# A GRU by repeated scans: two of seven turns without new reset gates, the addition of x on VectorE, and the squares of both streams in one operation

**Profiler page.** The page is one execution under the profiler, slowest core; times in us unless marked ns, Lnnn a source line. Parts: engine busy times, 40 slices in busy tenths (PEclk is TensorE's granted clock), DMA queues, the critical chain, the costliest instruction groups (busy, mean ns, idle before and its releaser), DMA issues. The chain is left out here.

```text
span 2273.4 us, 45335 instructions
## 1 busy us (share of the span) xinstructions
PE 2010.8 (88%) x18247; PEld 1699.2 (75%) x18247; DVE 1258.0 (55%) x2046; ACT 1000.8 (44%) x1836; POOL 229.0 (10%) x278
## 2 busy tenths in 40 slices
PE   7698999999988999569889968888888888888887
PEld 3377888888877888457667758888888888888886
DVE  2622332233345555345454437777777777777777
ACT  1210111011134555413233237777777777777776
POOL 0005710000001111222112000000000000000000
PEclk9799999999999999879999979999999999999999
DMA  9588720011134444455546421111111111111111
GB/s 324 195 364 315 281 92 16 39 55 55 55 93 156 151 153 154 152 191 185 204 146 206 148 93 39 52 49 47 47 51 51 51 51 51 51 51 51 51 51 60
DMA packets 126731, 262.85 MB, mean 116 GB/s; under 512 B 26421, under 2 KB 59445, under 8 KB 118090
## 3 DMA queue, kind: packets, MB, share of 16 engines
q1 hardware_dynamic: 108106, 201.14, 25.5%
q0 software_dynamic: 18560, 60.83, 7.5%
HBM read 144.49 MB, written 117.44 MB: 115 GB/s over the span
## 5 line engine op out<-in xcount | busy, mean ns | idle before, releaser
L1145 PE MATMUL gate_b<-steps_b,u_hi 128*128 128x128 f16 x4608 | 286.4, 220 | 59.9 <-DVE steps_b L1416 55.4
L1145 PEld LDWEIGHTS gate_b<-steps_b,u_hi 128*128 128x128 f16 x4608 | 258.4, 98 | 87.2 <-DVE steps_b L1416 69.2
L1355 DVE TENSOR_TENSOR_SCAN h_b<-keep_b,gain_b 128x520 f32<-128x520 f32 (+1 forms) x224 | 278.2, 1242 | 16.8 <-DVE gain_b L1393 2.9
L600 DVE TENSOR_TENSOR plain<-plain,factor_s 128x512 f32<-128x512 f32 x64 | 44.0, 688 | 376.3 <-PE factor_s L527 344.2
L564 ACT ACTIVATE plain<-up_s 128x512 f32<-128x512 f32 x64 | 38.3, 599 | 454.4 <-PE up_s L527 454.4
L1145 PE MATMUL gate_b<-h_b,u_hi 128*128 128x128 f16 x3072 | 195.9, 220 | 17.8 <-DVE h_b L1355 15.7
L1145 PEld LDWEIGHTS gate_b<-h_b,u_hi 128*128 128x128 f16 x3072 | 178.4, 97 | 29.9 <-DVE h_b L1355 26.9
L1278 ACT ACTIVATE cand_b<-gate_b 128x512 f32<-128x512 f32 (+1 forms) x224 | 134.2, 599 | 135.6 <-PE gate_b L1145 135.6
L1264 ACT ACTIVATE r_b<-gate_b 128x512 f16<-128x512 f32 (+1 forms) x224 | 133.8, 597 | 78.8 <-PE gate_b L1145 76.8
L903 PE MATMUL in_bank<-in_x_hi,w_hi 128*128 128x512 f32 x384 | 160.0, 417 | 3.2 <-DVE in_x_lo L1003 3.2
L904 PE MATMUL in_bank<-in_x_lo,w_hi 128*128 128x512 f32 x384 | 157.2, 409 | 0.0
(11 more groups left out here) (224 smaller groups left out, 4385.1 us busy)
## 6 DMA issues: line engine op xcount, KB each, us to landing
share_in_b<-input_shares SPq DMA_DIRECT2D x34, 768.0 KB, 5.3
input_shares<-in_shares SPq DMA_DIRECT2D x24, 1024.0 KB, 4.0
x_sorted<-nothing_s SPq DMA_DIRECT2D x1, 18432.0 KB, 48.0
rt_x_in<-x_sorted SPq DMA_DIRECT2D x72, 256.0 KB, 2.6
routed_rows<-rt_rows POOLq DMA_DIRECT2D x72, 256.0 KB, 2.4
plain<-x_t SPq DMA_DIRECT2D x17, 1024.0 KB, 6.7
x_rows<-in_x_dram SPq DMA_DIRECT2D x10, 1024.0 KB, 8.5
x_t<-x_cols SPq DMA_DIRECT2D x8, 1024.0 KB, 10.6
```

Of the source, the lines that this page charges most:

```text
L1145: ins = nc.tensor.matmul(to[:, m, :], weights[:, k, m * P:(m + 1) * P], columns[:, k, :], start=False, stop=m == KD - 1 and k == KD - 1, s ...
L1355: return nc.vector.tensor_tensor_scan(flat(to), flat(keep), flat(gain), 0.0, ALU.mult, ALU.add)
```

**Timings so far.**

| | us |
|---|---|
| three runs | 2274.29, 2276.7, 2277.91 |
| median | 2276.7 |
| profiled execution, its own time | 2275.21 |
| its span, first to last instruction | 2273.4 |
| TensorE busy | 2010.8 (88%) |
| VectorE busy | 1258.0 (55%) |
| ScalarE busy | 1000.8 (44%) |
| GpSimd busy | 229.0 (10%) |

**Task.**

```
z = sigmoid(xzt + h @ U_z + vz)
r = sigmoid(xrt + h @ U_r + vr)
hh = tanh(xht + r * h @ U + vh)
h_new = (1.0 - z) * h + z * hh
```

**Modification.** In turns 1 and 6 no reset gate is computed: the groups of matmuls for it, ScalarE's sigmoids and the seeds for turn 1 go, and the candidate uses the gate of the turn before. In turn 6 the step of r*h is r times the step of h, one operation. VectorE does these products right after each stream's scan of the turn before (`reset_states(b, k + 1)`). VectorE adds x in turn 0 of the next chunk, behind its first products, and GpSimd has nothing left. The last change is computed in turn 2 instead of 1. `steps`, `change`, `square` hold both streams in one tensor, so that ScalarE sums the squares of both in one operation (its limit is doubled): of turn 4 at the end of turn 6, of turn 5 at the end of turn 0 of the next chunk, of turn 6 at the end of turn 4 there, and of the last change at the end of its turn 5.

```diff
+RESETS = (0, 2, 3, 4, 5)
-BOUNDS = [KD * CH * x * x for x in [2e-3] * FINE + [1e-6]]
+BOUNDS = [B * KD * CH * x * x for x in [2e-3] * FINE + [1e-6]]
...
+        resets = lambda c, k: c * len(RESETS) + sum(t <= k for t in RESETS)
...
+                    reset_next = ahead and (k + 1) % TURNS in RESETS
...
+                    if k in RESETS:
...
+                    else:
+                        if reset_next:
+                            seed(0, R)
+                        total(0, Z, z_sum)
+                        if k < EXACT:
+                            seed(1, C, 0)
+                        total(0, C, c_sum)
+                        if reset_next:
+                            seed(1, R)
+                        total(1, Z, z_sum)
+                        if ahead:
+                            seed(0, Z)
+                        total(1, C, c_sum)
...
-                    reset_gate(0)
+                    if k in RESETS:
+                        reset_gate(0)
                     update_gate(0)
-                    reset_gate(1)
+                    if k in RESETS:
+                        reset_gate(1)
...
-                    if k > EXACT:
-                        for b in streams:
-                            act.wait_ge(rh_step_done[b], c * FINE + k - EXACT)
-                            nc.scalar.activation(square[b][:, k - EXACT - 1], steps[b][:, k - EXACT - 1], ACT.Square,
-                                                 accum_out=g.left[:, k - EXACT - 1, b, bass.ds(c, 1)]
-                                                 ).then_inc(squared[b], 1)
+
+                    if k == 0 and followed:
+                        square_steps(c - 1, EXACT + 2)
                     if k == 1 and followed:
-                        end(c)
+                        keep_y(c)
+                    if k == EXACT + 1 and followed:
+                        square_steps(c - 1, EXACT + 3)
+                    if k == EXACT + 2 and followed:
+                        square_change(c)
+                    if k == TURNS - 1:
+                        square_steps(c, EXACT + 1)
...
-            @block.gpsimd
-            def _(pool):
-                def add_x(c):
...
+                        else:
+                            dve.wait_ge(h_step_done[b], c * FINE + k - EXACT)
+                            nc.vector.tensor_tensor(rh_step(b, k), r[b][:], h_step(b, k), ALU.mult
+                                                    ).then_inc(rh_step_done[b], 1)
+
+                    if k in RESETS:
+                        for b in streams:
+                            reset_states(b, k)
+                    if k == 0 and followed:
+                        add_x(c)
+                    if k == EXACT - 1 and followed:
+                        changed(c)
...
+                        if k + 1 < TURNS and k + 1 not in RESETS:
+                            reset_states(b, k + 1)
```

More of the change, by code:

```diff
@@ L1194, in low @@
                     def low(b, gate, turns):
-                        pe.wait_ge((r_done if gate == R else cand_done)[b], turns)
+                        pe.wait_ge((r_done if gate == R else cand_done)[b], resets(c, k) if gate == R else turns)
                         if gate == C:
@@ L1240, in _, with keep_y, square_change, square_steps @@
             def _(act):
+                act.sem_inc(change_squared, 1)
+                for b in streams:
+                    act.sem_inc(y_kept[b], 1)
                 nc.scalar.activation(ident_r[:], g.ident[:], ACT.Copy).then_inc(ident_made, 1)
                 nc.scalar.activation(table_in[:], g.ones[:, 0:1], ACT.Sigmoid)
-                def end(count):
+                def keep_y(count):
                     for b in streams:
-                        act.wait_ge(y_turn_done[b], count)
-                        if not isinstance(count, int) or count > 1:
-                            act.wait_ge(y_stored[b], 16 * (count - 1))
+                        act.wait_ge(y_turn_done[b], count + 1)
+                        act.wait_ge(y_stored[b], 16 * count)
                         nc.scalar.activation(y_rows[b][:], y_turned[b][:], ACT.Copy).then_inc(y_kept[b], 1)
+                def square_change(count):
                     for b in streams:
                         act.wait_ge(change_done[b], count)
-                        nc.scalar.activation(square[b][:, FINE, 0], change[b][:], ACT.Square,
-                                             accum_out=g.left[:, FINE, b, bass.ds(count - 1, 1)]
-                                             ).then_inc(change_squared[b], 1)
+                    nc.scalar.activation(square[:, FINE, :, 0], change[:], ACT.Square,
+                                         accum_out=g.left[:, FINE, bass.ds(count - 1, 1)]).then_inc(change_squared, 1)
+                def square_steps(c, k):
+                    for b in streams:
+                        act.wait_ge(rh_step_done[b], c * FINE + k - EXACT)
+                    nc.scalar.activation(square[:, k - EXACT - 1], steps[:, k - EXACT - 1], ACT.Square,
+                                         accum_out=g.left[:, k - EXACT - 1, bass.ds(c, 1)]).then_inc(squared, 1)
                 def turn(c, k, followed):
@@ L1399, in turn @@
                             scan(h16[b], keep16[b], gain16[b]).then_inc(h_done[b], 1)
-                            continue
-                        nc.vector.tensor_tensor(after(gain[b]), z[b][:], cand[b][:], ALU.mult).then_inc(gain_done[b], 1)
-                        dve.wait_ge(gain_done[b], n + 1)
-                        if k == EXACT + 1 and followed:
-                            dve.wait_ge(y_done[b], c + 1)
-                        scan(state(b, k), keep[b], gain[b]).then_inc(h_done[b], 1)
@@ L1644, in build @@
         g.u_hi, g.u_lo = [sb(f"u_{s}", [P, 3, KD, D], F16) for s in ("hi", "lo")]
[L1645 removed]
+        g.left = sb("left", [P, CHECKS, CHUNKS], F32)
         g.settled = sb("settled", [1, 1], I32)
```

135 lines of the change are left out of this document (73 added, 62 removed).

**Forecast.** Dependence chains were taken to bound turn 5 and the opening of turn 0, with TensorE nearly full elsewhere. Period 57.4 to 52.4 us, fifteen times (75), plus 2.4 and 2 at the ends: 80 saved, 2196 us, range 2181 to 2214.

**Effect.** Change in run time: -3.6%.

The changed kernel takes 2193.27 us (median of 4 runs, 2191.23 to 2195.7) against 2275.49 us of the kernel before on the same chip (4 runs): ratio 0.964, 95% interval 0.9622 to 0.9658. The prediction was 2196 us, in a range of 2181 to 2214. The profiled execution took 2191.23 us, with a span of 2189.4 us; before it was 2273.4.

What follows compares the result with a forecast made beforehand.

Steps and rivals of the forecast that it cites:

- Turns 5 and 6: First reset group of turn 5 to that of the next turn 0: predicted 14.38 us instead of 16.10, gain 1.72.
- Opening of turn 0: Stream 0's reset matmuls to its candidate matmuls in turn 0: predicted 3.2 us instead of 4.86, gain 1.7.
- C0 of turn 0 to R0 of turn 2: Stream 0's candidate matmuls of turn 0 to its reset matmuls of turn 2: predicted 10.1 us against 11.9, gain 1.8.
- Turn 2: Turn 2 takes on the two change operations (1.3 us): predicted net loss about 0.15 us, 7.2 in the sum.
- Turns 3 and 4: Turns 3 and 4 of each chunk: predicted to keep their order and 17.48 us.
- the first chunk's gain: First chunk, candidate matmuls of turn 0 to reset matmuls of turn 2: predicted 8.7 us instead of 11.1, gain 2.4.
- the tail's: From the last turn 5 to the first comparison, 25.2 us before: predicted gain 2 us.
- (a): Rival: only TensorE's work is saved, 4.2 us a chunk, every wait staying or coming back: 2209 us; chance 0.2.
- (b): Rival: fewer waits, product at 0.43 us and x additions fitting before the candidate: 5.9 a chunk, 2183 us; chance 0.08.
- (c): Rival: worse VectorE queue, new operations of turns 0, 1, 5 on the chain at half the places: 2228 us; chance 0.06.
- (d): Rival: TensorE's clock falls to 1.2 GHz after turn 6's wait, 0.9 us more per group, 2311 us with eight; chance 0.02.
- (e): Rival: less convergence, a sum of squares passes its limit, step-by-step version runs: at least 5500 us more; chance 0.02.

**Why the prediction was right.**

**The period.** Predicted 52.4, measured 52.25. The causes held one by one: the gates are worth 3.82 a chunk; x on VectorE 1.33, by the end of the slow-down of VectorE beside GpSimd; the joined squares 0.16. In sum 5.31 for 5.16, so 0.15 is counted twice: all that isn't the gates is worth 1.34 with the gates present, and x and the squares 1.49 with the gates out, if they add up. The total is nearer than its parts: the five stretches missed by +0.16, +0.02, -0.24, +0.04 and -0.07, and that the first and third nearly cancel is luck. The parts summed to 52.34, which was rounded up.

**Turns 5 and 6** came 0.16 later than laid out (14.54 for 14.38). The new product took 0.693 us, as chosen between 0.43 and 0.69, and Z1's wait is 1.08 where I had about 1.2. Half of the miss lies in turn 5 (8.50 for 8.42 up to Z0), the rest at the two seeds and the switch back (0.63 where I took 0.57) and in rounding.

**Opening of turn 0**: 3.20 for 3.18. The mechanism was as told, but the 0.02 is two misses that cancel: the reset gate starts 1.98 behind R0 where the layout had 2.07, and the product 0.74 behind the gate where it had 0.63. The square of 2048 elements takes 1.902 us in the median, for 1.9 from two rows at other sizes. The Trainium skill ("ScalarE: Activation LUTs", "Rules for kernel authors") budgets about 0.3 us and 0.83 ns an element for an activation whose bias is a [128,1] operand, an estimate of 2.0 here; these squares name no bias. The measurement, 0.1 lower, decides: by that estimate the opening would have been 3.3.

**C0 of turn 0 to R0 of turn 2**: 9.86 for 10.1, and 9.97 by first matmuls. The mechanism was as told, and its term was sized too large: Z0 of turn 1 stands 4.03 behind C0 where I had 4.31. The additions of x make gain 0 0.38 late, not 0.56, mostly since the second product started 0.38 after C0 where I had 0.49, and the handover from scan to TensorE took 1.29 where I had 1.40 (scan start 1766.15 to Z0 at 1767.44). TensorE's full stretch behind it was laid out at 5.83 and is 5.94 by first matmuls. The terms listed there don't give the 27.7: with the transposes at 1.0 they come to 27.9. With the 0.87 from the start of the transposes to the next group they come to 27.8, and so does what was measured behind Z0.

**Turn 2** 7.24 for 7.2; by first matmuls it grew by the 0.15 that was laid out, though the opening shortened by 0.11 (3.03 for 3.14), not 0.2, and gain 0 stands 0.26 further behind C0, not 0.3 to 0.4. **Turns 3 and 4** 17.41 for 17.48, the first chunk's gain 2.3 for 2.4, the tail's 2.2 for 2.

**The sum.** 80 us were forecast, and from C0 of the first chunk on it is 82.1. Nearly all of the missing 2.1 is the period, which shrank by 5.16 and went into the sum with 5.0. The profiled execution was 1.9 faster still, by an earlier start of the scan part, which the prediction did not have and which the other runs show to be no effect of the change.

**The rivals.** (a) Only TensorE's work saved, 2209: out; the gates gave 3.82 of the 4.2 that their work is, one of the two seeds standing in C0's wait, but x gave 1.33 besides. (b) Fewer waits, 2183: the product took its 0.69 and the additions made gain 0 0.38 late, so neither of its two conditions held. (c) A worse VectorE queue, 2228: out; without the two additions in VectorE's queue R0 of turn 2 came 0.29 sooner, where the new order had them at 0.56. (d) The clock: 1.00 in all five stretches of the chunk, with the waits of 1.34 and 1.08 in them. It was 0.52 from 1337.00 to 1346.73, behind a wait of 18.99 us ahead of the scan part. (e) The fallback did not run.

**What to carry to other kernels.**

Lay the new order out on the handovers of the old trace, engine by engine, rather than adding up removed work: here work removed was 4.2 us a chunk, the time 5.2. An operation of an engine off the path can be the costliest of all if it slows the engine on the path: two GpSimd additions of 1.19 us made the opening 1.54 us longer. And when work is moved out of the way of one engine, look at which queue is next: moving it bought 1.1 of 1.7 us, mostly because the product of the next turn then stood behind VectorE's scan.

**What was not expected.**

Periods repeat to about 0.01 us, but the point at which the repeating part begins moved by 2 us between two executions of the same program, and by up to 6.8 us among all of them (C0 of the first chunk at 1346.05 to 1352.83), in code that all these kernels share. The largest of these differences show within the first 100 us; where the 2 us between two executions of one program arise is not shown. For edits below that, one profile and its period tell more than one whole time: the squares apart cost 0.16 us a period, which a single time of 2199.71 would have put at 6 us.

A turn of differences with no reset gate is bound by VectorE at 3.3 to 3.4 us a stream (1781.11, 1784.52 and 1787.85 are 3.41 and 3.33 apart), with TensorE idle more than 1 us in each. It was still the shorter way: turn 5 took 6.74 us where it had taken 8.50.
